# A graph-attention layer on one core: K|V copies ahead of scans, bias split on GpSimd, and the one-hot for long rows on VectorE

### Which function is being tuned?

```python
mask = adj.astype(jnp.float32) + jnp.eye(n, dtype=jnp.float32)
q = (h @ Wq.T + bq).reshape(n, N_HEADS, D_K)
k = (h @ Wk.T + bk).reshape(n, N_HEADS, D_K)
v = (h @ Wv.T + bv).reshape(n, N_HEADS, D_K)
scores = jnp.einsum('nhd,mhd->hnm', q, k) / jnp.sqrt(jnp.float32(D_K))
scores = jnp.where(mask[None, :, :] == 0, jnp.float32(-1000000000.0), scores)
attn = jax.nn.softmax(scores, axis=-1)
ctx = jnp.einsum('hnm,mhd->nhd', attn, v).reshape(n, D_MODEL)
attn_out = ctx @ Wo.T + bo
h1 = _layer_norm(h + attn_out, ln1_g, ln1_b)
ff = jax.nn.relu(h1 @ W1.T + b1) @ W2.T + b2
h2 = _layer_norm(h1 + ff, ln2_g, ln2_b)
```

### What was edited?

- VectorE scans tiles 0, 1 and 2 after K|V copies 3, 7 and 11; tiles 3 and 4 after all copies (before: tiles 0 to 4 after copies 3, 5, 7, 9, 11). ScalarE's checks follow suit.
- The Q, output and feed-forward biases are split into three bf16 parts on GpSimd, not on VectorE.
- On the load queue, W_o and small biases come before adjacency tile 4, W_1 before tile 6, W_2 before tile 7, and tile 8 before the steps; in the steps the loads run 9 tiles ahead, not 8.
- The 32 small matmuls of `fold_b2` stand in step 0 behind its sum, not at the start of step 1.
- The one-hot is one comparison on VectorE in step 9 and not 17 activations on ScalarE in step 10; the gathers and the scan of long rows come a step sooner.
- From step 9 on ScalarE does the exponential ahead of the relus; for item 16 also ahead of `spread_2`.
- TensorE sums item 16 by its halves, each once it is weighed.

```diff
-AHEAD = 8
+AHEAD = 9
+EARLY_SCANS = {3: 0, 7: 1, 11: 2}
...
@@ sync
-            for t in range(2, 5):
-                load_adj(t)
-            sp.dma_start(wo[:, :, 0:D], w_o.rearrange("(k p) n -> p k n", p=P)).then_inc(wo_in, 16)
             sp.dma_start(ln1_cols[:], ln1_columns).then_inc(wo_in, 16)
             sp.dma_start(bias_blocks[:], ...).then_inc(wo_in, 16)
+            load_adj(2)
+            load_adj(3)
+            sp.dma_start(wo[:, :, 0:D], w_o.rearrange("(k p) n -> p k n", p=P)).then_inc(wo_in, 16)
             sp.dma_start(b1[:], b_1).then_inc(w1_in[0], 16)
+            load_adj(4)
             for r in range(TABLE_PARTS):
                 sp.wait_ge(table_written[r], 16 * T // TABLE_PARTS)
             load_adj(5, paced=True)
-            load_adj(6, paced=True)
             for c in range(4):
                 ... W_1 ...
-            load_adj(7, paced=True)
+            load_adj(6, paced=True)
             for c in range(4):
                 ... W_2, ln2 ...
+            load_adj(7, paced=True)
+            load_adj(8, paced=True)
@@ gpsimd (the same six lines leave the head of VectorE's list)
+            pool.wait_ge(biases_in, 48)
+            g.tensor_copy(b_hi, b_raw).then_inc(bias_step, 1)
+            ...
+            g.tensor_tensor(bias_parts[64:96, :], b_rest[64:96], b_mid[64:96], ALU.subtract).then_inc(bias_step, 1)
...
-                if j == LONG - 4:
+                if j == LONG - 5:
                     long_own()
+                elif j == LONG - 4:
+                    long_first(range(4))
                 elif j == LONG - 3:
-                    long_first(range(SLOTS))
+                    long_first(range(4, 8))
@@ tensor
-                if t == T // 2:
+                if t == 4:
                     pe.wait_ge(wo_in, 48)
...
             def sum_slots(p):
-                pe.wait_ge(weighed, p + 1)
-                for k in range(KD):
-                    for a in parts:
+                for a in parts:
+                    if tile_of(p) is None and a == 0:
+                        pe.wait_ge(long_half_weighed, 1)
+                    else:
+                        pe.wait_ge(weighed, p + 1)
+                    for k in range(KD):
...
-                if p == 1:
-                    pe.wait_ge(w1_in[0], 48)
-                    pe.wait_ge(w1_in[1], 32)
-                    fold_b2()
                 if p < ITEMS:
                     sum_slots(p)
...
                 if p == 0:
+                    pe.wait_ge(w1_in[0], 48)
+                    pe.wait_ge(w1_in[1], 32)
+                    fold_b2()
                     pe.wait_ge(wo_sums_ready, 1)
                 if p < ITEMS:
                     project(p)
...
-                elif p == SCANNED_BY + 2:
+                elif p == SCANNED_BY + 1:
                     pick_lists()
@@ scalar
-                if t >= 3 and t % 2 == 1 and t < 13:
-                    check((t - 3) // 2)
+                if t in EARLY_SCANS:
+                    check(EARLY_SCANS[t])
             for t in range(T):
                 q_copy(t)
+                if t in (3, 7):
+                    check(3 if t == 3 else 4)
...
+                if SCANNED_BY < j < LONG:
+                    exponent(j)
...
                     relu(j - 2, 0)
                     relu(j - 2, 1)
-                if j < LONG:
+                if j <= SCANNED_BY:
                     exponent(j)
...
-                if j == SCANNED_BY + 2:
-                    mark_places()
             h1_copy(LONG - 1)
+            exponent(LONG)
             spread_2(LONG - 2)
-            exponent(LONG)
@@ vector
             for t in range(T):
                 kv_copy(t)
-                if t >= 3 and t % 2 == 1 and t < 13:
-                    scan((t - 3) // 2)
+                if t in EARLY_SCANS:
+                    scan(EARLY_SCANS[t])
             dve.wait_ge(wo_in, 48)
             v.tensor_reduce(wo[:, :, D], wo[:, :, 0:D], AX.X, ALU.add).then_inc(wo_sums_ready, 1)
+            scan(3)
+            scan(4)
...
-            def code_places():
+            def mark_places():
...
+                dve.wait_ge(checked, T)
+                v.tensor_tensor(onehot, col_no[:, 0:P].unsqueeze(1).to_broadcast([P, T, P]),
+                                place_code[:].unsqueeze(2).to_broadcast([P, T, P]), ALU.is_equal).then_inc(onehot_ready, 1)
...
                 elif j == SCANNED_BY + 1:
-                    code_places()
-                elif j == LONG - 3:
+                    mark_places()
+                elif j == LONG - 4:
                     scan_long()
                     mask_long()
```

More of the change, by code:

```diff
@@ L140, in build @@
         marks = sb("marks", [P, T])
+        minus_marks = sb("minus_marks", [P, T])
         run = sb("run", [P, 2, 2 * T])
@@ L160, in build @@
         onehot = adj_ring[:, 1, 0:N // 2].bitcast(F16).rearrange("p (t n) -> p t n", t=T)
-        place_sq = adj_ring[:, 4, 0:N // 2].bitcast(BF16).rearrange("p (t n) -> p t n", t=T)
         long_gath = [adj_ring[:, 2 * a:2 * a + 2].rearrange("p r n -> p (r n)")[:, 0:SLOTS * 2 * D].bitcast(F32)
@@ L247, in build @@
         weighed = sem("weighed")
+        long_half_weighed = sem("long_half_weighed")
         ctx_summed = sem("ctx_summed")
@@ L289, in build @@
         place_coded = sem("place_coded")
-        place_squares = sem("place_squares")
         onehot_ready = sem("onehot_ready")
@@ L469, in _ @@
                    allow_small_or_imprecise_dtypes=True).then_inc(pool_consts, 1)
+            pool.wait_ge(biases_in, 48)
+            g.tensor_copy(b_hi, b_raw).then_inc(bias_step, 1)
+            pool.wait_ge(bias_step, 1)
+            g.tensor_tensor(b_rest, b_raw, b_hi, ALU.subtract).then_inc(bias_step, 1)
+            pool.wait_ge(bias_step, 2)
+            g.tensor_copy(b_mid, b_rest).then_inc(bias_step, 1)
+            pool.wait_ge(bias_step, 3)
+            g.tensor_copy(bias_parts[0:32, :], b_hi[0:32]).then_inc(bias_step, 1)
+            g.tensor_copy(bias_parts[32:64, :], b_mid[32:64]).then_inc(bias_step, 1)
+            g.tensor_tensor(bias_parts[64:96, :], b_rest[64:96], b_mid[64:96], ALU.subtract).then_inc(bias_step, 1)
             pool.wait_ge(bias_step, 6)
@@ L973, in copy_places @@
                 af(places[:], bank[TURN_BANK][:, 0:T], ACT.Copy).then_inc(places_copied, 1)
[L975 to L982, removed]
             def long_indices():
@@ L1023, in _ @@
                     copy_places()
-                elif j == SCANNED_BY + 3:
+                elif j == SCANNED_BY + 2:
                     long_indices()
@@ L1089, in _ @@
             v = nc.vector
[L1091 to L1100, removed]
             def kv_copy(t):
@@ L1136, in _ @@
             v.tensor_tensor(h1_shift[:], ln1_cols[:, KD:2 * KD], b2_cols, ALU.add).then_inc(h1_shift_ready, 1)
-            for t in range(5, EARLY):
-                scan(t)
+            scan(5)
             masks(0, 0, EARLY)
@@ L1243, in weigh @@
                                            wts[:, a * SLOTS:(a + 1) * SLOTS].unsqueeze(3).to_broadcast([P, SLOTS, H, DK]), ALU.mult)
+                    if tile_of(p) is None and a == 0:
+                        last.then_inc(long_half_weighed, 1)
                 last.then_inc(weighed, 1)
@@ L1281, in mark_long @@
                 v.tensor_scalar(marks[:], idx[:, :, NBRS], PRESENT, None, ALU.is_lt).then_inc(marked, 1)
+                v.tensor_scalar(minus_marks[:], idx[:, :, NBRS], PRESENT, -1.0, ALU.is_lt, ALU.mult).then_inc(long_step, 1)
                 v.tensor_scalar(codes[:, :, 0:SLOTS], idx[:], -1.0, float(N), ALU.mult, ALU.add).then_inc(long_step, 1)
@@ L1286, in mark_long @@
                     a, b = i % 2, 1 - i % 2
-                    dve.wait_ge(long_step, 2 + i)
+                    dve.wait_ge(long_step, 3 + i)
                     last = v.tensor_tensor(run[:, b, T:2 * T], run[:, a, T:2 * T], run[:, a, T - d:2 * T - d], ALU.add)
                     last.then_inc(marked if d == 8 else long_step, 1)
-            def code_places():
+            def mark_places():
                 dve.wait_ge(places_copied, 1)
-                v.scalar_tensor_tensor(out=place_code[:], in0=places[:], scalar=float(N), in1=marks[:],
+                v.scalar_tensor_tensor(out=place_code[:], in0=places[:], scalar=float(N), in1=minus_marks[:],
                                        op0=ALU.subtract, op1=ALU.mult).then_inc(place_coded, 1)
+                dve.wait_ge(place_coded, 1)
+                dve.wait_ge(checked, T)
+                v.tensor_tensor(onehot, col_no[:, 0:P].unsqueeze(1).to_broadcast([P, T, P]),
+                                place_code[:].unsqueeze(2).to_broadcast([P, T, P]), ALU.is_equal).then_inc(onehot_ready, 1)
             def scan_long():
@@ L1301, in scan_long @@
                                        op0=ALU.is_lt, op1=ALU.mult).then_inc(long_step, 1)
-                wait_alone(dve, long_step, 6)
+                wait_alone(dve, long_step, 7)
```

### What did one profiled run look like?

The page is one execution under the profiler, slowest core; times in us unless marked ns, Lnnn a source line. Parts: engine busy times, 40 slices in busy tenths (PEclk is TensorE's granted clock), DMA queues, the critical chain, the costliest instruction groups (busy, mean ns, idle before and its releaser), DMA issues.

```text
span 302.5 us, 4737 instructions
## 1 busy us (share of the span) xinstructions
PE 252.8 (84%) x1508; PEld 217.6 (72%) x1508; DVE 223.5 (74%) x307; ACT 168.5 (56%) x486; POOL 153.4 (51%) x177
## 2 busy tenths in 40 slices
PE   8996999250899998988987699599999599998690
PEld 7442477140899997987976699589999499987480
DVE  0975914979078999999998998909899996975201
ACT  1133536921408788678679357956583647752531
POOL 6400047777726766766766467726778772000001
PEclk9999899756559999999999799959999989999897
DMA  6999668888971866856956435603382621000000
GB/s 212 366 401 404 217 212 252 266 252 263 319 259 24 274 165 207 276 148 230 289 150 224 119 79 159 165 30 98 116 302 80 180 75 31 20 1 17 20 21 16
DMA packets 31560, 52.45 MB, mean 173 GB/s; under 512 B 7017, under 2 KB 12909, under 8 KB 31419
## 3 DMA queue, kind: packets, MB, share of 16 engines
q1 hardware_dynamic: 18328, 27.54, 28.7%
q0 software_dynamic: 10480, 19.86, 21.2%
q10 hardware_dynamic: 2726, 4.73, 4.2%
HBM read 60.70 MB, written 6.42 MB: 222 GB/s over the span
## 4 chain that ended last, share of the span: by engine, by line
PE 37%; DVE 28%; issue 10%; DMA 9%; ACT 6%; SPq 5%; POOL 3%; POOLq 0%; DVEq 0%; ACTq 0%
PE psum L653 11%; PE psum L667 9%; DMA adj_ring<-in_adj_dram 8%; DVE idx L1114 7%; PE psum L635 6%; DVE prod L1185 4%; DVE pv L1241 4%; SPq L364 4%; DVE sc L1196 4%; PE psum L643 3%; PE psum L589 3%; POOL gath L475 2%; PE psum L612 2%; ACT adj_ring L979 2%; ACT hid L899 1%
## 5 line engine op out<-in xcount | busy, mean ns | idle before, releaser
L475 POOL DMA_INDIRECT gath<-kv_table,idx x112 | 114.6, 1023 | 71.9 <-issue 54.9
L653 PE MATMUL psum<-h_t,w 128*128 128x128 f32 x544 | 71.8, 287 | 4.9 <-ACT h_t L967 4.9
L653 PEld LDWEIGHTS psum<-h_t,w 128*128 128x128 f32 x544 | 69.3, 203 | 6.5 <-ACT h_t L967 5.5
L667 PE MATMUL psum<-w,hid 128*128 128x256 f32 x272 | 63.7, 387 | 3.5 <-ACT hid L899 3.5
L667 PEld LDWEIGHTS psum<-w,hid 128*128 128x128 f32 x272 | 51.4, 194 | 10.4 <-ACT hid L899 3.7
L635 PE MATMUL psum<-eye,pv 128*128 128x128 f32 x288 | 39.3, 297 | 15.8 <-DVE pv L1241 15.8
L635 PEld LDWEIGHTS psum<-eye,pv 128*128 128x128 f32 x288 | 36.1, 155 | 17.8 <-issue 11.0
L852 ACT ACTIVATE squares<-adj_ring,minus_half 128x2048 f16<-128x2048 int32 x16 | 31.9, 1995 | 23.6 <-DVE gath L1106 13.5
L899 ACT ACTIVATE hid<-psum,b_fold 128x128 f32<-128x128 f32 x136 | 38.8, 368 | 9.7 <-PE psum L653 9.3
L1196 DVE TENSOR_REDUCE sc<-prod 128x64 f32<-128x2048 f32 x17 | 38.9, 2286 | 0.6
L1241 DVE TENSOR_TENSOR pv<-gath,psum 128x2048 f32<-128x2048 f32 x16 | 36.6, 2287 | 1.6
(11 more groups left out here) (148 smaller groups left out, 287.4 us busy)
## 6 DMA issues: line engine op xcount, KB each, us to landing
adj_ring<-in_adj_dram SPq DMA_DIRECT2D x64, 256.0 KB, 7.0
kv_table<-gath ACTq DMA_DIRECT2D x16, 256.0 KB, 5.2
gath<-kv_table SPq DMA_DIRECT2D x13, 256.0 KB, 2.9
w<-in_w_dram SPq DMA_DIRECT2D x8, 256.0 KB, 5.5
out_dram<-outs SPq DMA_DIRECT2D x16, 128.0 KB, 2.9
gath<-kv_table,idx POOLq DMA_INDIRECT x112, 4.2
xt<-in_x_t_dram SPq DMA_DIRECT2D x3, 512.0 KB, 8.4
wkvq<-in_w_kvq_dram SPq DMA_DIRECT2D x3, 256.0 KB, 3.5
```

The source lines that it names most:

```text
L475: pool.indirect_dma_start(dst, None, table, bass.IndirectOffsetOnAxis(ap=ids, axis=0), bounds_check=N - 1, oob_is_err=False).then_inc(done ...
L653: last = mm(bank[FF1_BANK + f // HALF_FB][:, bass.ts(f % HALF_FB, P)], w1[:, k, bass.ts(f, P)], h1_t[:, k], start=f % HALF_FB == 0 and k = ...
L667: last = mm(dst, hid[:, f], w2[:, f], start=False, stop=f == FB - 1, skip_group_check=True)
```

### How long did it take before?

| | |
|---|---|
| time, median of 3 runs | 304.07 us (303.89 to 304.31) |
| the profiled execution: its time, its span | 304.36 us, 302.5 us |
| busy, share of the span | PE 84%, DVE 74%, ACT 56%, POOL 51% |
| mean granted TensorE clock | 0.909 of full |
| the chain that ended last, by engine | PE 37%, DVE 28%, issue 10%, DMA 9%, ACT 6% |

### What happened to the run time?

Change in run time: -2.5%.

| | before | after |
|---|---|---|
| time, median | 303.98 us (4 runs) | 296.35 us (296.07 to 297.29, 4 runs) |
| ratio | | 0.9754, 95% interval 0.9729 to 0.978 |
| the profiled execution: time, span | 304.36, 302.5 us | 296.09, 294.4 us |
| busy PE / DVE / ACT / POOL | 84 / 74 / 56 / 51% | 83 / 75 / 55 / 55% |
| mean granted TensorE clock | 0.909 | 0.919 |

What follows compares the result with a forecast made beforehand. Three stretches of the chain were to become shorter, the work they lose landing mostly in idle time: 2.5 + 7.5 + 4.5 + 2.8 and about 1 us make 18 us, 304 - 18 = 286 us, range 279 to 295 us.

Steps and rivals of the forecast that it cites:

- K|V stage: Copies filling the table: two scans fewer start gathers and tile 5 4 to 5 us sooner, 2 to 3 us lost again.
- Fold of b2: VectorE's 9.0 us wait in step 1: moved to step 0, the small matmuls save 7 to 8 us.
- Load of tile 15 a step sooner: Load queue in the steps: asking for tile 15 a step sooner gives about 1 us.
- Long rows: Two steps around ScalarE's 4.78 us lose 7.0 us; with the comparison on VectorE, 4 to 5 us are saved.
- End: Last item: the 3.69 us sum overlaps half with the second weighing, 1.8 us; earlier exponential gives about 1 us.
- strongest way to the other side: Tiles 6 and 7 some 7 us late, exponentials stalling steps 9 to 15: costs 20 us, ends at 306; slower 0.04.

### Why was the prediction wrong in size?

The direction was right, and the gain was 7.6 us where 18 were forecast. The main cause: with the weights asked for ahead of adjacency tiles 6 and 7, and with a queue that waits for the first half of each load to land before it asks for the second, the tiles arrive late; VectorE stands 5.6 us for tile 6 and 5.0 us for tile 7, which takes back nearly all that the part of the change ahead of step 9 brought. With these waits of the queue taken out, and all else as in the change, the kernel took 290.04 us instead of 296.35 (0.9564 of the kernel before on the same chip, where the change has 0.9754); with the old order of loads and the waits kept it took 291.45 us (0.9605). Either cure is enough, so it takes both, the order and the waits, to make the tiles late. The 7.6 us that remain come mostly from the one-hot: that part alone, put into the kernel before, took 297.62 us against 303.12. No run takes the earlier copies, the bias split on GpSimd or the place of W_o by itself.

Point by point, as the span shows it; the forecast terms add up to 18 us, the measured ones, with -0.3 us between the products of tiles 2 and 8 that no term covers, to the 8.1 us of span:

- K|V stage (two scans fewer between the copies, the table full 4 to 5 us sooner, about 2 us lost again to the wait for tile 6), forecast 2 to 3 us; measured -2.9 us at the products of tile 1. This step failed first and is off by the most, 5.4 us, at both of its terms. That TensorE would stop standing behind the copies was right: the last copy ends 5.4 us sooner. But the last write of the table took 5.36 us to land where it had taken 2.00, so that the table was full only 2.0 us sooner and the scan of tile 5 began 1.4 us sooner. In the 5 us before that write the engines that move data carried 397 GB/s, and 200 GB/s in the kernel before; no run takes this apart. Then the wait of 5.6 us for tile 6 came, which cost 4.3 us net where about 2 were counted.
- Fold of b2 (32 small matmuls moved out of step 1, where VectorE stood 9.0 us for them), forecast 7 to 8 us; measured 4.1 us from the products of tile 1 to those of tile 2. The 9.0 us wait vanished as said, and 5.0 us for tile 7 stood in its place. With the fold alone put back, its wait was 2.98 us, with the order of loads put back too 8.61 us: behind a late tile the fold was nearly free, so that taking it away brought 1.1 us of span, and 5.8 us with the tiles in time (one execution of each kernel). By this the term is worth much less than even the 4.1 us.
- Load of tile 15 a step sooner, forecast 1 us; measured 1.0 us, between the products of tile 8 and the sum of step 9; VectorE's wait of 0.85 us for a tile there is gone.
- Long rows (one comparison on VectorE for the activations on ScalarE), forecast 4 to 5 us; measured 4.8 us between the sums of steps 9 and 15. The size is in part luck. The comparison took 2.29 us on VectorE, as counted, but cost TensorE 0.8 us and not 2.3 where it was put in alone: 6.3 us were saved there. Against that stand about 1.8 us for the exponentials ahead of the relus, which the sum put at nothing in these steps.
- End (the sum of item 16 by halves, 1.8 us, and the earlier exponential, 1 us), forecast 2.8 us; measured 1.4 us. The two were added, but both work on the same wait, and TensorE had stood only 1.28 us there in the kernel before. The sum came 17.1 us after that of step 15 instead of 18.7 us, and 17.1 us as well in the one execution with all exponentials put back.

The forecast named the right danger as its strongest way to the other side (tiles 6 and 7 late, 7 us each, exponentials that hold up the second layer) and gave a slower kernel 4 chances in 100. The lateness was no rare case: in all three kernels with the new order and the queue's waits VectorE stood 5.0 to 5.6 us for tile 6 and 3.4 to 5.0 us for tile 7, and the exponentials cost about 1.8 us. The rest of that price of 20 us did not come: the granted clock in 84 to 92 us was 0.66, against 0.59 before. The error was to count the full lateness only there, and in the sum about 2 us of it for tile 6 and 1 to 2 us for tile 7 and the half clock. The trace before had the numbers that were needed: the four parts of W_1 held the queue for 7.0 us and those of W_2 for 7.1 us, since it asks for the second half only when the first has landed, and that is what each load placed ahead costs what stands behind it. Against that there was only the earlier start, which came to 1.4 us at tile 5.

The Trainium skill ("DMA: Bandwidth & Descriptors", section "Anatomy of one DMA — SWDGE (gpsimd) path") says that the engines which move the data never wait on semaphores, and that such waits happen on the issuing sequencer before dispatch. These loads are issued from SyncE and not from GpSimd, and the traces agree for them too: in the changed kernel the issues of W_1's parts stretch from 42.99 to 51.1 us, and without the waits between them from 42.13 to 44.5 us.

### What carries over to other kernels?

When loads share one issuing queue and the queue waits for landings, a load put ahead costs all behind it its whole time to land; write down, for each consumer, when it needs its load and when it now gets it, before counting any gain upstream. Two waits that lie over each other are worth little one by one: taking away the fold, a wait of 9.0 us, brought 1.1 us until the tile beside it was in time. An operation of another engine put ahead of work that TensorE needs is safe only where that engine is on time; the exponentials ahead of the relus held TensorE up in just the two steps in which VectorE had extra work (one execution). And two cures of one wait are worth about that wait, once: the halves and the early exponential were forecast at 2.8 us together against a wait of 1.28 us.

### What did the runs show of the hardware?

- Holding loads back brought the gathers little. With the weights and tiles 6 and 7 asked for at once, 369 GB/s moved in 51 to 62.5 us instead of 253; nine gathers were issued in either, with 5.0 us as their median time to landing in that stretch instead of 4.7, and one wait of 0.85 us for a gather appeared in step 1. The single quarter of a tile took longer (9.1 us to land instead of 5.2), but it was asked for sooner.
- The same 32 small matmuls of the fold took 6.83 us in the kernel before, where the granted clock was 0.50 throughout 76 to 84 us, that is 1.2 GHz. In the kernel after they came right behind 3.67 us of busy TensorE and took 4.00 us; the clock was 0.50 in 70 to 72 us and 0.91 in 72 to 74 us. The Trainium skill ("TensorE: Matmul & The Clock Gate", Part 1) says that the lower clock is the default and that activity releases it. The kernel after agrees, but the one with the exponentials put back bears it out less well: there the same matmuls came behind the same 3.67 us, took 6.83 us again, and the clock stayed at 0.50. So the earlier place of the fold does not by itself make it faster.
- In one kernel time and granted clock went together. The one with the old order of loads took 289.26, 289.75, 293.15 and 295.36 us at mean granted clocks of 0.939, 0.934, 0.925 and 0.908. That does not make the clock the cause: the kernel after took its shortest time, 296.07 us, at the lowest of its clocks, 0.908, and its longest, 297.29 us, at 0.920. Why the clock differs from run to run is open.
